# Attention and a 32-expert layer on eight cores: the last casts moved into the expert blocks, x-row buffers doubled, wq and the x1 stores moved

## What was changed

Experts 26 to 29 are cast ahead of the gathers, 26 now before attention has ended; 30 and 31 are cast in twelve slices, one every five blocks from block 4 on. A gather waits for the last expert that its block can belong to, by the order of the list, and no longer for the expert of the block's own number. The x rows get eight buffers and are gathered further ahead; the second four lie over the routing tables, so the routing weights are computed ahead of the blocks, between the additions of the shared expert. The load of wq is issued once the first 16 x tiles have landed. The stores of x1 for tiles 0 to 7 are issued by ScalarE, and the store of xn2T to DRAM comes after the last xn store.

```diff
+NPRE = 30
+def _first_block(e):
+    return max(e, (NT * (e - 26)) // 128)
+def _last_expert(j):
+    return max(e for e in range(32) if _first_block(e) <= j)
...
-    xg = at("xg", 196608, 4096, BF16)
+    xga, xgb = at("xga", 196608, 4096, BF16), at("xgb", 180224, 4096, BF16)
+    def x_rows(i):
+        return (xga, xgb)[i // 4 % 2][:, i % 4 * 1024:(i % 4 + 1) * 1024]
...
-            if t < 8:
-                SYN.wait_ge(o_add, t + 1)
-                x1_store(t)
-            if t == 11:
-                SYN.wait_ge(ln_xT, 8)
-                SYN.dma_start(out=d_xt...).then_inc(xt_out, 16)
+        SYN.wait_ge(ln_xT, 8)
+        SYN.dma_start(out=d_xt...).then_inc(xt_out, 16)
...
                 row_norm(t)
+                if t < 8:
+                    SCA.dma_start(out=d_yout[t * 128:(t + 1) * 128, :],
+                                  in_=xst[:, t * 1024:(t + 1) * 1024]).then_inc(x1_out[x1_group[t]], 16)
...
-        for h in range(9, 16):
-            shared_add(h)
+        shared_add(9)
+        weight_sums()
+        for k in range(6):
+            shared_add(10 + k)
+            row_weights(k)
+        VEC.drain().then_inc(r_wk, 1)
...
-            if i == 16:
-                weight_sums()
-            if 17 <= i < 23:
-                row_weights(i - 17)
...
-        wload(w_q, wq[:], d_wq, 8)
+        GPS.wait_ge(a_x[7], 32)
+        wload(w_q, wq[:], d_wq, 8)
         GPS.wait_ge(a_x[7], 64)
+        def cast_slice(e, c):
+            dst, src, c0 = (d_wg, d_wallg, c * 2048) if c < 4 else (d_wd, d_walld, (c - 4) * 2048)
+            GPS.dma_start(out=dst[e * 128:(e + 1) * 128, c0:c0 + 2048],
+                          in_=src[e * 128:(e + 1) * 128, c0:c0 + 2048]).then_inc(pre_s[e % 2], 16)
...
+        cast_done(24)
+        for c in range(6):
+            cast_slice(26, c)
         GPS.wait_ge(av_done, NIT)
         GPS.wait_ge(yt_done, 32)
         GPS.dma_start(out=wdn[:], in_=d_wshr[:, 16384:24576], max_dma_last_dim=8192).then_inc(wsh_in[2], 16)
-        precast_sliced(26)
-        precast_sliced(27)
-        for e in range(28, 32):
-            GPS.wait_ge(pre_s[e % 2], 96 * ((e - 26) // 2))
-            precast_sliced(e)
+        for e in range(27, NPRE):
+            cast_done(e - 2)
+            for c in range(6):
+                cast_slice(e, c)
...
-            if j < 32:
-                cast_done(j)
+            if j >= 1 and _last_expert(j) > _last_expert(j - 1):
+                cast_done(_last_expert(j))
...
-        for i in (4, 5, 6):
-            GPS.wait_ge(b_tp, i - 3)
+        GPS.wait_ge(r_wk, 1)
+        for i in range(4, 8):
             gather_x(i)
         for i in range(4, NBLK):
+            if i + 4 < NBLK:
+                GPS.wait_ge(b_tp, i - 3)
+                gather_x(i + 4)
             if i + 3 < NBLK:
                 GPS.wait_ge(b_up, i)
                 gather_g(i + 3)
-                GPS.wait_ge(b_tp, i)
-                gather_x(i + 3)
                 GPS.wait_ge(b_down, i)
                 gather_d(i + 3)
+                if i % 5 == 4 and i // 5 < 6 * (32 - NPRE):
+                    cast_slice(NPRE + i // 5 // 6, i // 5 % 6)
```

More of the change, by code:

```diff
@@ L239, in build_nc @@
     r_oh, r_ohs, r_ohmm, r_list = sem("r_oh"), sem("r_ohs"), sem("r_ohmm"), sem("r_list")
-    r_diag, r_eb = sem("r_diag"), sem("r_eb")
+    r_diag, r_eb, r_wk = sem("r_diag"), sem("r_eb"), sem("r_wk")
     s_gate, s_up, s_silu, s_mul = sem("s_gate"), sem("s_up"), sem("s_silu"), sem("s_mul")
@@ L247, in build_nc @@
     gath_d = [sem(f"gathd{s}") for s in range(NSLOT)]
-    xg_in = [sem(f"xg_in{s}") for s in range(4)]
+    xg_in = [sem(f"xg_in{s}") for s in range(8)]
     b_tp, b_xT, b_gate, b_up = sem("b_tp"), sem("b_xT"), sem("b_gate"), sem("b_up")
@@ L323, in sync_program @@
                           in_=xn4[:, (t % 4) * 1024:(t % 4 + 1) * 1024]).then_inc(xn_out[t % 4], 16)
-            if t < 8:
-                SYN.wait_ge(o_add, t + 1)
-                x1_store(t)
-            if t == 11:
-                SYN.wait_ge(ln_xT, 8)
-                SYN.dma_start(out=d_xt.rearrange("p (cc k) -> p cc k", cc=8),
-                              in_=xn2T[:].rearrange("p (cc k) -> p cc k", cc=8)[:, :, 0:1024]).then_inc(xt_out, 16)
+        SYN.wait_ge(ln_xT, 8)
+        SYN.dma_start(out=d_xt.rearrange("p (cc k) -> p cc k", cc=8),
+                      in_=xn2T[:].rearrange("p (cc k) -> p cc k", cc=8)[:, :, 0:1024]).then_inc(xt_out, 16)
         for j in range(2):
@@ L658, in block_tp @@
         def block_tp(i):
-            TEN.wait_ge(xg_in[i % 4], 16 * (i // 4 + 1))
+            TEN.wait_ge(xg_in[i % 8], 16 * (i // 8 + 1))
             if i == 0:
@@ L666, in block_tp @@
                 ins = TEN.transpose(pbt[:, cc * 128:(cc + 1) * 128],
-                                    xg[:, (i % 4) * 1024 + cc * 128:(i % 4) * 1024 + (cc + 1) * 128], idn[:])
+                                    x_rows(i)[:, cc * 128:(cc + 1) * 128], idn[:])
             ins.then_inc(b_tp, 1)
@@ L1353, in precast, with cast_done @@
                           ).then_inc(pre[e % 2], 16)
+        def cast_done(e):
+            if e < 26:
+                GPS.wait_ge(pre[e % 2], 32 * (e // 2 + 1))
+            else:
+                GPS.wait_ge(pre_s[e % 2], 96 * ((e - 26) // 2 + 1))
         for e in range(26):
@@ L1392, in gather_g @@
             s = j % NSLOT
-            if j < 32:
-                cast_done(j)
+            if j >= 1 and _last_expert(j) > _last_expert(j - 1):
+                cast_done(_last_expert(j))
             GPS.indirect_dma_start(
                 out=wsl[:, s * WROW:s * WROW + 8192], out_offset=None,
-                in_=d_wg[0:min(j + 1, 32) * 128, :],
+                in_=d_wg[0:(_last_expert(j) + 1) * 128, :],
                 in_offset=bass.IndirectOffsetOnAxis(ap=idxw[:, j:j + 1], axis=0),
@@ L1404, in gather_d @@
                 out=wsl[:, s * WROW + 8192:(s + 1) * WROW], out_offset=None,
-                in_=d_wd[0:min(j + 1, 32) * 128, :],
+                in_=d_wd[0:(_last_expert(j) + 1) * 128, :],
                 in_offset=bass.IndirectOffsetOnAxis(ap=idxw[:, j:j + 1], axis=0),
@@ L1410, in gather_x @@
             GPS.indirect_dma_start(
-                out=xg[:, (i % 4) * 1024:(i % 4 + 1) * 1024], out_offset=None, in_=d_xn[:, :],
+                out=x_rows(i), out_offset=None, in_=d_xn[:, :],
                 in_offset=bass.IndirectOffsetOnAxis(ap=idxx[:, i:i + 1], axis=0),
-                bounds_check=last_tok, oob_is_err=False).then_inc(xg_in[i % 4], 16)
+                bounds_check=last_tok, oob_is_err=False).then_inc(xg_in[i % 8], 16)
         for g in range(4):
```

## The program it belongs to

```python
x = x + attention(layernorm(x))        # 16 heads of 64, keys and values from a latent of rank 128
x = x + experts(layernorm(x))
# attention: k, v = split((xn @ w_kv_down) @ w_kv_up); q = xn @ w_q; causal softmax; @ w_out
# x is (4, 4096, 1024): 4 sequences, two cores on each
def experts(h):
    shared = (silu(h @ shared_gate_w.T) * (h @ shared_up_w.T)) @ shared_down_w.T
    p = softmax(h @ router_weight.T)               # 32 experts
    top_w, top_idx = the 6 largest of p, normed to a sum of 1
    gate, up = split(h @ gate_up_proj[e])          # 1024 -> 2 x 512
    y_e = (silu(gate) * up) @ down_proj[e]         # 512 -> 1024
    return sum over the 6 experts of top_w * y_e + shared
```

## Baseline

| what | value |
|---|---|
| median of three runs | 2204.4 us (2199.91 to 2295.3) |
| the profiled execution | 2197.87 us |
| its span, slowest core (core 7) | 2195.8 us |
| spans of the eight cores | 2162.4 to 2195.8 us |
| TensorE busy | 1729.1 us, 79% |
| VectorE, ScalarE, GpSimd busy | 956.5, 954.4, 560.2 us |
| software_dynamic queue q0 (GpSimd's) | 296.42 MB, 71.8% of the DMA engines' time |
| hardware_dynamic queue q1 (SyncE's) | 138.26 MB, 18.1% |

### Its profile

The page is one execution under the profiler, slowest core; times in us unless marked ns, Lnnn a source line. Parts: engine busy times, 40 slices in busy tenths (PEclk is TensorE's granted clock), DMA queues, the critical chain, the costliest instruction groups (busy, mean ns, idle before and its releaser), DMA issues.

```text
span 2195.8 us, 33023 instructions; the slowest of 8 cores (2162.4 to 2195.8 us)
## 1 busy us (share of the span) xinstructions
PE 1729.1 (79%) x9469; PEld 827.0 (38%) x9469; DVE 956.5 (44%) x1676; ACT 954.4 (43%) x1093; POOL 560.2 (26%) x589
## 2 busy tenths in 40 slices
PE   1668788877878788954766999999999999975552
PEld 1323333333333333422333454455454545532121
DVE  4664636365463632520851242222222322214676
ACT  3757878787777879513121222222222222220000
POOL 6000000000000000101003444445444444416452
PEclk8789999999999999976988999999999999997776
DMA  8899999999999999999996788787888886479997
GB/s 212 201 107 115 107 114 108 112 111 112 111 111 110 111 111 215 166 154 147 142 243 218 253 270 288 239 298 256 290 287 278 283 285 203 130 231 311 326 327 264
DMA packets 112304, 436.79 MB, mean 199 GB/s; under 512 B 39824, under 2 KB 40208, under 8 KB 100560
## 3 DMA queue, kind: packets, MB, share of 16 engines
q0 software_dynamic: 74960, 296.42, 71.8%
q1 hardware_dynamic: 37184, 138.26, 18.1%
HBM read 749.43 MB, written 196.61 MB: 431 GB/s over the span
## 4 chain that ended last, share of the span: by engine, by line
PE 49%; DMA 15%; DVE 13%; ACT 9%; issue 8%; DVEq 2%; another core or an unknown queue 2%; ACTq 1%; POOL 1%; SPq 0%; POOLq 0%
PE pbB L703 10%; PE pbB L709 9%; PE pbS L685 9%; ACT pT L813 7%; PE pbS L468 6%; PE pbB L483 6%; DMA xnrows<-xn 5%; DMA cb<-ys,posu 4%; PE pbt L666 3%; DVE cb L1308 3%; PE pbt L436 3%; DMA xg<-xnrows,idxx 3%; DMA xs<-xp 2%; DVE kmx L968 1%
## 5 line engine op out<-in xcount | busy, mean ns | idle before, releaser
L813 ACT ACTIVATE pT<-pbS 128x1024 bf16<-128x1024 f32 x544 | 533.6, 1021 | 84.9 <-PE pbS L468 78.3
L483 PE MATMUL pbB<-pT,V 128*128 128x512 bf16 (+3 forms) x1280 | 338.5, 355 | 29.4 <-DVE pT L1024 19.2
L892 ACT ACTIVATE ysb<-pbS 128x1024 f32<-128x1024 f32 x127 | 129.9, 1023 | 424.6 <-PE pbS L685 399.0
L1282 DVE TENSOR_TENSOR hmb<-pbB,hss 128x512 bf16<-128x512 f32 x127 | 87.9, 692 | 408.0 <-PE pbB L709 238.2
L703 PE MATMUL pbB<-wbytes,xT 128*128 x1016 | 244.6, 384 | 20.6 <-DVE xT L1273 9.7
L685 PE MATMUL pbS<-wbytes,hTb 128*128 x1016 | 240.1, 379 | 1.3 <-ACT ysb L892 0.9
L709 PE MATMUL pbB<-wbytes,xT 128*128 x1016 | 240.3, 380 | 0.0
L1403 POOL DMA_INDIRECT wbytes<-wdbf,idxw x126 | 125.3, 994 | 320.3 <-PE pbS L685 296.3
L1348 POOL DMA_DIRECT2D wgbf<-wallg x26 | 13.1, 502 | 720.5 <-DMA wdbf<-walld 665.8
L483 PEld LDWEIGHTS pbB<-pT,V 128*128 128x128 bf16 x1280 | 118.9, 99 | 147.6 <-issue 63.8
L899 ACT ACTIVATE hss<-pbB 128x512 bf16<-128x512 f32 x127 | 75.8, 597 | 204.4 <-PE pbB L703 156.9
(11 more groups left out here) (210 smaller groups left out, 2182.0 us busy)
## 6 DMA issues: line engine op xcount, KB each, us to landing
ys<-ysb SPq DMA_DIRECT2D x127, 512.0 KB
wgbf<-wallg POOLq DMA_DIRECT2D x26, 2048.0 KB, 47.3
wdbf<-walld POOLq DMA_DIRECT2D x26, 1024.0 KB, 56.6
xs<-xp SPq DMA_DIRECT2D x32, 512.0 KB, 6.1
wgbf<-wallg POOLq DMA_DIRECT2D x24, 512.0 KB, 41.9
xst<-xp SPq DMA_DIRECT2D x16, 512.0 KB, 31.9
yout<-xst SPq DMA_DIRECT2D x16, 512.0 KB, 45.7
cb<-yout SPq DMA_DIRECT2D x16, 512.0 KB
```

The lines of the kernel that those rows point to most:

```text
L483: ins = TEN.matmul(pY[:, h * 512 + q0:h * 512 + q0 + w], V_P[hp % 2][:, kt * 192 + h * 64:kt * 192 + h * 64 + 128], pT[:, (s % 4) * 1024 + ...
L813: SCA.activation(out=pT[:, (s % 4) * 1024:(s % 4 + 1) * 1024], in_=pS[:, (s % 2) * 1024:(s % 2 + 1) * 1024], func=AF.Exp).then_inc(e_done, 1)
L892: SCA.activation(out=ysb[:, (i % 2) * 1024:(i % 2 + 1) * 1024], in_=pbS[:, (i % 2) * 1024:(i % 2 + 1) * 1024], func=AF.Copy).then_inc(b_y, 1)
```

## Forecast, written ahead of the run

TensorE was taken to pace the expert blocks, and saturated DMA transfers the stretch ahead of them. Terms -55 - 6 + 8 + 3 = -50 us took 2204 to about 2150 us, range 2112 to 2188.

## Measured

Run time went down by 1.2%.

Over 18 executions each, the changed kernel took 2177.9 us in the median against 2203.5 us before: 25.6 us less, a ratio of 0.988 (95% interval 0.986 to 0.991). The forecast was 2150 us, 54 us less, so a little under half of the expected gain came.

A forecast was written before the change was run, and what follows sets the result against it.

The forecast's parts named there:

- The terms of the forecast: Whole kernel: -55 us ahead of the blocks, -6 at the start, +8 of stalls in blocks, +3 for routing weights.
- What was said to fit: Blocks 4 to 59: 55 us of moved cast transfers nearly all fit into spare DMA time, about 48 us.
- 48 us of slack: Blocks 4 to 59: spare DMA time in some 340 us at a share near 0.86.
- 8 us of stalls: Blocks 4 to 59: allowance for stalls from the added cast transfers, with eight row buffers hiding most latency.
- this way to fail: Blocks: slices saturate DMA, gathers and y stores late; near 2220 us; slower by over 2% given 0.05.
- The price: Cost of one expert's cast, about 27.7 us of full DMA (665.8 / 24), used ahead of and in the blocks.
- Forecast: 55 us: Ahead of the blocks: two thirds of 45 us and of 22 us of waits go, plus some first weight waits.
- the three casts that were to leave the stretch: Ahead of the blocks: expert 26 starts earlier, 30 and 31 go into the blocks; up to 83 us of transfers leaves.
- The later load of wq: Start: wq's 4 MB leave the first 40 us, norms wait less for x; 6 us gained, all kept.
- The routing weights ahead of the blocks: Ahead of the blocks: computing the routing weights there costs another 3 us.
- The 7.2 us counted as a wait for block input: Ahead of the first block: TensorE's wait for block input, part of 74 us of waits in all.

## Looking back

### Why the forecast was right in direction and half wrong in size

**The main cause of the outcome.** The change removed 62 us from the stretch between the start of the output projection and the first expert block, and the two experts cast inside the blocks took about 42 us back. With those casts left out (so experts 30 and 31 had no weights) the same kernel took 2136.3 us, with them 2177.9 us, before the change 2203.5 us. The terms of the forecast add up to -50 us, which gives 2154 us and not the 2150 that it named. The median core measured -62 us ahead of the blocks, with the routing weights in it, -4 before, +38 in the blocks and -2 behind: the miss is in the blocks.

**What was said to fit did not fit; this is the step that failed.** The forecast put 55 us of cast transfers into blocks 4 to 59, found 48 us of slack in a DMA share of 0.86, and allowed 8 us of stalls. These 8 us are the term that was mis-sized: the blocks grew by 38 us, 34 of them between blocks 4 and 60. The packets' times there, added up and divided by 16 engines, come to 358 us with the casts' twelve slices and 289 us without, 69 us more, and the stretch without them, 330 us long, had 41 us to spare. So 28 us did not fit, and the stretch grew by more, to 369 us. In this program a gather of weights is issued only three blocks ahead, when its slot comes free; with the engines at a share of 0.97 to 0.98 it landed late. TensorE waited 31 us for weights from 1200 to 1560 us in the mean of the cores, and not at all before. After a wait of 7.34 us the first eight matmuls took 3.57 us instead of 1.89. GpSimd's next gathers wait for TensorE in turn, so idle time that the DMA engines have meanwhile may be lost; that is read from the program and not measured by itself. The forecast had named this way to fail, slices that saturate the DMA engines so that gathers come late, at 55 us of transfers and 20 us of queueing, with a chance of 0.05 for slower by over 2%. It is what happened, at about half of that size.

**Why 5.8 us a slice and not 4.6.** The price came from attention, where hardly anything but casts ran: GpSimd waited 27.7 us an expert, 4.6 us for a sixth of it. The casts there were issued 28.8 us apart, as the wait leaves out the time to issue, so an expert's price was 1 us low. In the blocks a slice's packets share the engines with gathers and stores of ys. The sum of packet times isn't a fixed amount of work either: with the x gathers back behind the weights the same slices raised it by 56 us only, 289 to 345 us, at a share of 0.90, and the stretch was still longer, 384 us. So the 69 us seem to hold time in which packets wait for one another, which is an inference, and the share by itself doesn't tell whether a gather comes in time. A second reason is untested: the trace has attention's casts in packets of 32 KB and the slices in packets of 4 KB.

**The rivals for the loss.** It was neither the order of the gathers nor the earlier start: with the slices left out TensorE was busy for 100 us in each 100 us from 1150 to 1350 us (core 5), and blocks 4 to 60 took 330 us. With the x gathers put back behind the weights the kernel became slower, 2188.7 us. Smaller lumps did not help: with the slices cut in halves, the same total, blocks 4 to 60 took 367 us beside 369 us.

**The gain ahead was sized well and explained badly.** Forecast: 55 us, by fewer casts, with the stores' new queue as a help. Measured: 62 us; TensorE's wait for normed rows fell from 51 to 15 us (means of the cores), and that for the first x rows from 25 us to 5. But the two parts only work together. With the x1 and xn2T stores back on SyncE's queue, and the casts moved, the stretch took 245 us; with the stores split, and all casts ahead, 282 us, since TensorE waited 67 to 77 us for x gathers that stood behind the last cast; with both, 208 us; with neither, in the kernel before, 270 us. The first of these had a time of 2216.9 us, slower than before the change. Of the three casts that were to leave the stretch, expert 26's left it only in part: it was issued at about 822 us instead of 900, but the cast that waits for its end was issued at 942 us instead of 958 (medians of the cores), so it ended 16 us earlier.

**Reading the queues.** A 256 KB store of normed rows took 46.2 us to land (median, core 5) when 512 KB x1 stores stood between them in one queue, 36.1 us with fewer casts beside it, and 21.7 us once the x1 stores had a queue of their own. The Trainium skill, "DMA: Bandwidth & Descriptors", section "Queues, rings and completion order", says that each DMA engine goes round the queues that have work. The traces agree: with a queue of their own for the large stores, the small ones no longer wait behind them (36.1 to 21.7 us). The same page of the Trainium skill says under "Issuing engines are not separate DMA queues" that issuing from several engines only saves the time to issue. Here the measurement decides: the move was worth 39 us (2216.9 against 2177.9 us).

**The smaller steps.** The later load of wq was priced at 6 us; the first output projection came 4 us earlier (895 to 891 us), with no run that isolates it. The routing weights ahead of the blocks were priced at 3 us; TensorE's waits for VectorE's additions there rose from 3.7 to 5.7 us in the mean of the cores. The longer lead of the x gathers was given no gain of its own: it is worth 11 us beside the slices. The 7.2 us counted as a wait for block input stand in their row as "issue", a wait with no cause in the profile, so nothing there told what would shorten it.

**What the casts' move was worth alone.** With all six casts ahead and everything else of the change the kernel took 2181 to 2184 us, with two of them in the blocks 2178 us. By the move the stretch ahead fell by 74 us and the blocks grew by 63 us. So most of the measured gain, some 20 of 25.6 us, was there without the two experts in the blocks, from what goes with their move.

What stays open: what fewer slices, say one expert's, would give; how much of a slice's price its packets of 4 KB have; and why the casts ahead of the blocks come later than before.

### What to carry to other kernels

Work moved off a saturated stretch into one with a DMA share of 0.86 has to be priced at the place where it goes, with a margin: here 69 us went into 41 us of spare time, fetches with a fixed lead came late, and the loss, 34 to 39 us, was more than the excess of 28. When two transfers share a queue and only the small one is waited for, try the large one on another engine's queue, and then look at what stands in the third queue. Two parts of a change that free the same resource can't be priced one by one: in the stretch ahead the changed kernel won 25 us without the split of the stores, lost 12 us without the move of the casts, and won 62 us with both.

### What had not been expected of the hardware

Moving eight 512 KB stores from one issuing engine's queue to another's (and the xn2T store behind the others, which by itself changed nothing) changed no byte of the traffic, and cut the median landing time of the stores left behind from 36.1 to 21.7 us on core 5, while the DMA engines were full (share 1.02 from 900 to 1000 us). A sixth of an expert's cast cost 4.6 us in attention, where the casts ran nearly alone (27.7 us an expert), and raised the packet time by 5.8 us as a slice between gathers. Transfer rate and DMA share also part ways: without the casts the blocks moved 290 to 297 GB/s at a share of 0.87 to 0.92, with them 269 to 271 GB/s at 0.98 (core 5).
